# New orders for all five engines, new PSUM homes, and more zero products at the start of a fused attention and expert kernel

**Profiler page.** The page is one execution under the profiler, slowest core; times in us unless marked ns, Lnnn a source line. Parts: engine busy times, 40 slices in busy tenths (PEclk is TensorE's granted clock), DMA queues, the critical chain, the costliest instruction groups (busy, mean ns, idle before and its releaser), DMA issues.

```text
span 117.9 us, 2196 instructions; the slowest of 8 cores (115.9 to 117.9 us)
## 1 busy us (share of the span) xinstructions
PE 101.1 (86%) x741; PEld 64.5 (55%) x741; DVE 83.1 (70%) x219; ACT 62.3 (53%) x124; POOL 22.8 (19%) x51
## 2 busy tenths in 40 slices
PE   0396999886988899999999999799895898999980
PEld 0354774453545585554444456464573487878850
DVE  0244436768999798688989986954746457999881
ACT  4000559276993372598991025496571513999700
POOL 8722520000000220200003702029602002000050
PEclk9999999999999999999999999999999999999999
DMA  3899997999950000007044000131300000000004
GB/s 56 209 203 288 327 206 83 264 303 356 340 227 0 0 6 0 0 3 95 0 89 92 0 0 0 34 63 23 66 0 0 6 0 0 0 0 6 0 28 152
DMA packets 9551, 10.39 MB, mean 88 GB/s; under 512 B 6492, under 2 KB 7972, under 8 KB 9028
## 3 DMA queue, kind: packets, MB, share of 16 engines
q1 hardware_dynamic: 9444, 10.22, 33.7%
q10 hardware_dynamic: 96, 0.03, 0.1%
HBM read 8.39 MB, written 0.55 MB: 76 GB/s over the span
## 4 chain that ended last, share of the span: by engine, by line
PE 50%; DVE 29%; DMA 6%; issue 5%; ACT 4%; SPq 2%; POOL 1%; DVEq 0%; POOLq 0%
PE ps L1081 15%; PE ps L1343 6%; PE ps L1351 6%; PE ps L1344 6%; DMA x<-x 6%; DVE rl L1040 5%; DVE ew_s L1036 4%; DVE mx L884 4%; PE ps L1138 3%; DVE x L909 2%; DVE st L912 2%; DVE sfc L1000 2%; PE ps L1201 2%; ACT rdx L653 2%; PE ps L1315 2%
## 5 line engine op out<-in xcount | busy, mean ns | idle before, releaser
L487 POOL TENSOR_TENSOR rstd<-ve,neghalf 128x2 f32<-128x2 f32 x8 | 5.6, 698 | 51.9 <-DVE ve L854 51.9
L884 DVE TENSOR_REDUCE mx<-ps 128x8 bf16<-128x512 f32 x16 | 10.2, 679 | 4.4 <-PE ps L1081 4.4
L604 ACT ACTIVATE prob<-ps 128x512 f32<-128x512 f32 x16 | 8.3, 606 | 2.8 <-PE ps L1221 2.8
L566 ACT ACTIVATE xT<-ps 128x512 f32<-128x512 f32 x4 | 2.4, 598 | 13.5 <-PE ps L1138 13.4
L1343 PE MATMUL ps<-ewh,rh 128*128 128x512 f16 x24 | 9.1, 379 | 0.0
L1344 PE MATMUL ps<-ewl,rh 128*128 128x512 f16 x24 | 9.1, 379 | 0.0
L861 DVE TENSOR_SCALAR xn<-x,mv,rstd 128x256 f32<-128x256 f32 x16 | 6.0, 409 | 3.8 <-POOL rstd L487 3.8
L843 DVE BATCH_NORM_STATS2 st<-x 128x6 f32<-128x256 f32 x8 | 3.2, 422 | 7.9 <-DMA x<-x 7.6
L704 ACT ACTIVATE prob<-ps,cs 128x256 f32<-128x256 f32 x16 | 6.6, 467 | 4.0 <-PE ps L1406 4.0
L1138 PE MATMUL ps<-con_s,xn 128*128 128x128 f32 x32 | 6.1, 320 | 2.7 <-DVE xn L861 1.6
L1081 PE MATMUL ps<-wvo_s,att 128*128 128x256 f32 x32 | 7.8, 388 | 0.6 <-DVE att L898 0.6
(11 more groups left out here) (191 smaller groups left out, 245.2 us busy)
## 6 DMA issues: line engine op xcount, KB each, us to landing
ew_s<-ew SPq DMA_DIRECT2D x2, 1024.0 KB, 8.8
wvo_s<-wvo SPq DMA_DIRECT2D x2, 512.0 KB, 9.7
wfc_s<-wfc SPq DMA_DIRECT2D x1, 1024.0 KB, 11.8
wp_s<-wp SPq DMA_DIRECT2D x1, 1024.0 KB, 14.1
bst<-bias_lines SPq DMA_DIRECT2D x2, 320.0 KB, 6.6
x<-x SPq DMA_DIRECT2D x4, 128.0 KB, 4.2
wkq_s<-wkq SPq DMA_DIRECT2D x1, 512.0 KB, 12.4
out<-x SPq DMA_DIRECT2D x4, 128.0 KB, 1.8
```

The costliest lines, as they stand in the source:

```text
L604: act.activation(prob[l][:].rearrange("p (m r) t -> p m r t", m=KT)[:, :, r, cols(c)], psum(f"s{l}", c, r)[:].rearrange("p (m t) -> p m t" ...
L884: dve.tensor_reduce(dst, src, X, ALU.max).then_inc(emptied(f"m{l}{k}", c)[0], 1)
```

**Old kernel.**

- time, median of 3: 120.91 us (119.67 to 121.17)
- profiled execution: 119.7 us, span of its slowest core 117.9 us
- TensorE busy: 101.1 us (86%), 741 products
- VectorE busy: 83.1 us (70%)
- ScalarE busy: 62.3 us (53%)
- chain that ended last: PE 50%, DVE 29%, DMA 6%, issue 5%, ACT 4%
- granted clock of TensorE: 1.00 in nearly every stretch

**Task.**

```python
x = x + attention0(layernorm(x), ctx)      # T=512, S=64, 16 heads of 16, with a relative position bias
x = x + experts(layernorm(x))              # 8 experts, top 1: y = gate * (x @ W[argmax] + b[argmax])
x = x + attention1(layernorm(x), ctx)      # the same shapes, with bq, bk, bv, bo
x = x + ffn(layernorm(x))                  # the last stage:
#   h = bitlinear(x, w_fc) + gate * (x @ v.T @ fast_b.T @ u.T)
#   r = max(h, 0);  ffn = bitlinear(r * r, w_proj)
#   bitlinear(x, w) = x @ (tern(w) * mean|w|).T,  tern(w) = clip(round(w / mean|w|), -1, 1)
```

**Patch.** No piece of work is changed. The order of the pieces changes on all five engines, and most pieces get another PSUM bank. On the SP queue the four x tiles and the small side weights (`ls`) go out ahead of the constants (`lo`) and the key weights (`lk0`); the value weights (`lv0`) go out ahead of the bias tiles for the scores (`bt`), and `lp` ahead of `lk1`. FILL goes from 18 zero products to 22, and 13 of them are TensorE's first work, ahead of the side products (`sa`). The copy of the bias lines by VectorE (`bl`) comes behind the statistics of the last x tile (`n0a/1`). The diff, cut:

```diff
--- before.py
+++ after.py
@@ -91,11 +91,11 @@
 HOMES = {}
 for _text in """
-    bl 0 | ka0 1 | va0 7 | x0 2 3 | q0 4 6 | m00 1 1 | m01 7 2 | m02 2 7 | m03 0 1 | t0 7 3 | s0 3540 2064 | w0 5 7
...
+    bl 1 | ka0 3 | x0 2 4 | q0 5 6 | sa 0 | m01 3 6 | m03 1 7 | m00 2 2 | m02 7 3 | s0 4051 1704 | t0 2 6 | g0 6
...
@@ -103,40 +103,40 @@
             HOMES[_name, _c] = [int(digit) for digit in _digits]
 
 
-FILL = {("ka0", 0): 5, ("m01", 0): 1, ("s0", 0): 5, ("f1", 0): 4, ("s1", 0): 1, ("q1", 1): 1, ("l", 0): 2}
+FILL = {("x0", 0): 5, ("q0", 0): 2, ("sa", 0): 13, ("q0", 1): 1, ("f1", 0): 1}
 
 
 PROGRAMS = {
     "sp": """
-        xa/0 xb/0 lk0/0 xb/1 lc/0 xa/1 lo/0 lq0/0 ls/0 le0/0 bs/0 le1/0 bm/0 bt/0 lr/0 lv0/0 lf/0 lk1/0 lb/0 lv1/0
-        lp/0 tw/0 tf/0 tg/0 tx/0 tu/0 ya/0 yb/0 ya/1 yb/1
+        xa/0 xb/0 ls/0 xb/1 xa/1 lc/0 lo/0 lk0/0 lq0/0 le0/0 bs/0 le1/0 bm/0 lv0/0 bt/0 lf/0 lp/0 lk1/0 lb/0 lv1/0
+        lr/0 tf/0 tw/0 tg/0 tx/0 tu/0 ya/0 yb/0 ya/1 yb/1
     """,
     "pool": """
-        n0a/0 n0a/1 k00/0 k10/0 n1a/0 k01/0 n1a/1 n2b/0 k11/0 n2a/0 n2a/1 ub/0 ua/0 n2b/1 n3a/0 n3a/1 ya/0 yb/0
+        n0a/0 n0a/1 k10/0 k00/0 n1a/0 n1a/1 k11/0 k01/0 n2b/0 n2a/0 n2a/1 ub/0 ua/0 n2b/1 n3a/0 n3a/1 ya/0 yb/0
     """,
     "act": """
-        bl/0 x0/0 x0/1 k0/0 q0/0 es/0 q0/1 et/0 t0/0 z03/0 z02/0 z01/0 z00/0 we0/0 w0/0 t0/1 we1/0 d0/0 we2/0 z00/1
-        z01/1 z02/1 z03/1 v0/0 we3/0 w0/1 d0/1 v0/1 x1/0 sp/0 h/0 mk/0 g/0 x1/1 tw0/0 tw/0 tf0/0 tf1/0 mk/1 tw1/0
-        tf2/0 tf/0 g/1 h/1 tf3/0 tg/0 x2/0 q1/0 p1/0 tx/0 t1/0 x2/1 z10/0 z12/0 z11/0 z13/0 q1/1 p1/1 w1/0 d1/0 v1/0
...
+        bl/0 x0/0 k0/0 x0/1 q0/0 es/0 q0/1 et/0 t0/0 z00/0 z02/0 z03/0 z01/0 we0/0 w0/0 we1/0 we2/0 we3/0 d0/0 t0/1
+        z00/1 z01/1 z02/1 z03/1 v0/0 w0/1 sp/0 d0/1 v0/1 x1/0 tw0/0 tw1/0 tf0/0 tf1/0 mk/0 h/0 g/0 tw/0 x1/1 tf2/0
+        tf3/0 g/1 h/1 mk/1 tx/0 tf/0 x2/0 tg/0 q1/0 p1/0 t1/0 x2/1 z10/0 z11/0 z12/0 z13/0 q1/1 w1/0 d1/0 p1/1 t1/1
...
     """,
     "dve": """
-        n0t/0 n0s/0 n0a/0 bl/0 n0t/1 n0b/0 n0s/1 n0a/1 n0c/0 n0b/1 n0c/1 ka0/0 sa/0 q0/0 k0/0 m03/0 m01/0 m00/0 m02/0
-        q0/1 a0/0 m00/1 m01/1 g0/0 a1/0 m02/1 f0/0 m03/1 we0/0 d0/0 va0/0 sf/0 we1/0 we2/0 r0/0 we3/0 ob0/0 oa0/0
-        n1a/0 d0/1 n1b/0 n1c/0 g1/0 r0/1 ka1/0 x1/0 ob0/1 va1/0 g/0 oa0/1 oh/0 n1a/1 n1b/1 n1c/1 st/0 x1/1 xm/0 xn/0
-        gs/0 g/1 oh/1 b/0 ea0/0 xm/1 eb0/0 xn/1 eb1/0 gs/1 ea1/0 eb2/0 ea2/0 n2t/0 n2s/0 b/1 eb0/1 n2a/0 ea0/1 n2b/0
...
+        n0t/0 n0s/0 n0a/0 n0t/1 n0b/0 n0s/1 n0c/0 n0a/1 bl/0 n0b/1 n0c/1 ka0/0 sa/0 q0/0 m03/0 m00/0 q0/1 m01/0 k0/0
+        m02/0 a0/0 a1/0 g0/0 m02/1 m03/1 f0/0 m01/1 m00/1 va0/0 we0/0 we1/0 d0/0 we2/0 sf/0 g1/0 r0/0 we3/0 ob0/0
+        oa0/0 d0/1 n1a/0 n1b/0 n1c/0 r0/1 st/0 x1/0 oa0/1 va1/0 g/0 oh/0 ob0/1 n1a/1 xm/0 n1b/1 n1c/1 gs/0 xn/0 ka1/0
+        x1/1 b/0 ea0/0 g/1 oh/1 gs/1 eb0/0 xm/1 xn/1 b/1 ea1/0 eb1/0 eb2/0 n2t/0 ea2/0 n2s/0 ea0/1 n2a/0 n2b/0 n2c/0
...
         l/1 c2/0 c0/1 c2/1 c1/1 c3/1 ya/0 yb/0 ya/1 yb/1
     """,
     "pe": """
-        bl/0 ka0/0 x0/0 x0/1 q0/0 sa/0 q0/1 m01/0 m03/0 m00/0 m02/0 s0/0 t0/0 m00/1 m01/1 g0/0 z0/0 m02/1 m03/1 s0/1
-        f0/0 w0/0 t0/1 va0/0 d0/0 sb/1 z0/1 r0/0 v0/0 g1/0 w0/1 ob0/0 oa0/0 d0/1 v0/1 ka1/0 r0/1 x1/0 va1/0 ob0/1
-        oa0/1 g/0 eb0/0 ea0/0 h/0 mk/0 eb1/0 x1/1 ea1/0 b/0 g/1 eb2/0 ea2/0 mk/1 eb3/0 ea3/0 h/1 eb0/1 ea0/1 ea1/1
...
+        sa/0 bl/0 x0/0 ka0/0 x0/1 q0/0 q0/1 m02/0 m03/0 m00/0 m01/0 s0/0 t0/0 g0/0 z0/0 m02/1 m03/1 m00/1 m01/1 f0/0
+        w0/0 va0/0 s0/1 t0/1 d0/0 sb/1 z0/1 r0/0 g1/0 v0/0 w0/1 ob0/0 oa0/0 d0/1 v0/1 ka1/0 r0/1 va1/0 x1/0 oa0/1
+        ob0/1 g/0 ea1/0 eb0/0 h/0 mk/0 ea0/0 eb1/0 x1/1 b/0 ea2/0 g/1 eb2/0 ea3/0 mk/1 h/1 eb3/0 b/1 ea0/1 ea1/1
...
     """,
 }
 ORDERS = {e: [(w.split("/")[0], int(w.split("/")[1])) for w in text.split()] for e, text in PROGRAMS.items()}
```

More of the change, by code:

```diff
@@ L93 @@
 for _text in """
-    bl 0 | ka0 1 | va0 7 | x0 2 3 | q0 4 6 | m00 1 1 | m01 7 2 | m02 2 7 | m03 0 1 | t0 7 3 | s0 3540 2064 | w0 5 7
[L95 to L98, removed]
+    bl 1 | ka0 3 | x0 2 4 | q0 5 6 | sa 0 | m01 3 6 | m03 1 7 | m00 2 2 | m02 7 3 | s0 4051 1704 | t0 2 6 | g0 6
+    f0 4 | w0 5 6 | va0 3 | d0 5 0 | r0 2 5 | v0 5 4 | g1 3 | ob0 1 7 | oa0 7 1 | ka1 3 | x1 6 7 | va1 2 | g 0 3
+    eb0 5 5 | ea0 2 2 | h 6 2 | mk 1 1 | eb1 0 | ea1 4 | b 1 3 | eb2 7 1 | ea2 6 3 | x2 4 5 | q1 0 4 | f1 7
+    m13 4 5 | m10 2 3 | m12 5 2 | m11 6 1 | s1 3106 5013 | t1 2 2 | w1 7 7 | d1 0 5 | v1 6 4 | r1 7 3 | ob1 2 7
+    oa1 4 2 | sr 6 | x3 0 3 | l 1 7 | c0 0 4 | c1 4 3 | c2 5 1 | c3 6 6 | pb0 0 5 | pa0 2 7
 """.replace("\n", "|").split("|"):
@@ L120 @@
-        tf2/0 tf/0 g/1 h/1 tf3/0 tg/0 x2/0 q1/0 p1/0 tx/0 t1/0 x2/1 z10/0 z12/0 z11/0 z13/0 q1/1 p1/1 w1/0 d1/0 v1/0
-        t1/1 z11/1 z10/1 z13/1 z12/1 w1/1 d1/1 x3/0 v1/1 l/0 c0/0 x3/1 c1/0 c3/0 l/1 c2/0 c0/1 c2/1 c1/1 c3/1
+        bl/0 x0/0 k0/0 x0/1 q0/0 es/0 q0/1 et/0 t0/0 z00/0 z02/0 z03/0 z01/0 we0/0 w0/0 we1/0 we2/0 we3/0 d0/0 t0/1
+        z00/1 z01/1 z02/1 z03/1 v0/0 w0/1 sp/0 d0/1 v0/1 x1/0 tw0/0 tw1/0 tf0/0 tf1/0 mk/0 h/0 g/0 tw/0 x1/1 tf2/0
+        tf3/0 g/1 h/1 mk/1 tx/0 tf/0 x2/0 tg/0 q1/0 p1/0 t1/0 x2/1 z10/0 z11/0 z12/0 z13/0 q1/1 w1/0 d1/0 p1/1 t1/1
@@ L122 @@
+        v1/0 z11/1 z10/1 z13/1 z12/1 w1/1 x3/0 d1/1 v1/1 l/0 c0/0 x3/1 c1/0 c3/0 l/1 c2/0 c0/1 c2/1 c1/1 c3/1
     """,
     "dve": """
-        n0t/0 n0s/0 n0a/0 bl/0 n0t/1 n0b/0 n0s/1 n0a/1 n0c/0 n0b/1 n0c/1 ka0/0 sa/0 q0/0 k0/0 m03/0 m01/0 m00/0 m02/0
-        q0/1 a0/0 m00/1 m01/1 g0/0 a1/0 m02/1 f0/0 m03/1 we0/0 d0/0 va0/0 sf/0 we1/0 we2/0 r0/0 we3/0 ob0/0 oa0/0
-        n1a/0 d0/1 n1b/0 n1c/0 g1/0 r0/1 ka1/0 x1/0 ob0/1 va1/0 g/0 oa0/1 oh/0 n1a/1 n1b/1 n1c/1 st/0 x1/1 xm/0 xn/0
-        gs/0 g/1 oh/1 b/0 ea0/0 xm/1 eb0/0 xn/1 eb1/0 gs/1 ea1/0 eb2/0 ea2/0 n2t/0 n2s/0 b/1 eb0/1 n2a/0 ea0/1 n2b/0
@@ L128 @@
-        n2c/0 ea2/1 n2s/1 eb2/1 n2t/1 n2a/1 n2b/1 m13/0 m12/0 m11/0 m10/0 n2c/1 f1/0 m13/1 m10/1 d1/0 m11/1 m12/1
-        r1/0 ob1/0 oa1/0 n3a/0 sr/0 n3b/0 n3c/0 d1/1 x3/0 r1/1 ob1/1 oa1/1 n3a/1 l/0 n3b/1 n3c/1 c0/0 x3/1 c1/0 c3/0
+        n0t/0 n0s/0 n0a/0 n0t/1 n0b/0 n0s/1 n0c/0 n0a/1 bl/0 n0b/1 n0c/1 ka0/0 sa/0 q0/0 m03/0 m00/0 q0/1 m01/0 k0/0
+        m02/0 a0/0 a1/0 g0/0 m02/1 m03/1 f0/0 m01/1 m00/1 va0/0 we0/0 we1/0 d0/0 we2/0 sf/0 g1/0 r0/0 we3/0 ob0/0
+        oa0/0 d0/1 n1a/0 n1b/0 n1c/0 r0/1 st/0 x1/0 oa0/1 va1/0 g/0 oh/0 ob0/1 n1a/1 xm/0 n1b/1 n1c/1 gs/0 xn/0 ka1/0
@@ L130 @@
+        x1/1 b/0 ea0/0 g/1 oh/1 gs/1 eb0/0 xm/1 xn/1 b/1 ea1/0 eb1/0 eb2/0 n2t/0 ea2/0 n2s/0 ea0/1 n2a/0 n2b/0 n2c/0
+        eb0/1 ea2/1 n2s/1 eb2/1 n2t/1 n2a/1 n2b/1 m11/0 m10/0 m12/0 m13/0 n2c/1 f1/0 m12/1 m13/1 d1/0 m11/1 m10/1
+        r1/0 oa1/0 ob1/0 n3a/0 n3b/0 n3c/0 d1/1 x3/0 r1/1 sr/0 oa1/1 ob1/1 n3a/1 l/0 n3b/1 n3c/1 c0/0 x3/1 c1/0 c3/0
         l/1 c2/0 c0/1 c2/1 c1/1 c3/1 ya/0 yb/0 ya/1 yb/1
@@ L132 @@
     "pe": """
-        bl/0 ka0/0 x0/0 x0/1 q0/0 sa/0 q0/1 m01/0 m03/0 m00/0 m02/0 s0/0 t0/0 m00/1 m01/1 g0/0 z0/0 m02/1 m03/1 s0/1
-        f0/0 w0/0 t0/1 va0/0 d0/0 sb/1 z0/1 r0/0 v0/0 g1/0 w0/1 ob0/0 oa0/0 d0/1 v0/1 ka1/0 r0/1 x1/0 va1/0 ob0/1
-        oa0/1 g/0 eb0/0 ea0/0 h/0 mk/0 eb1/0 x1/1 ea1/0 b/0 g/1 eb2/0 ea2/0 mk/1 eb3/0 ea3/0 h/1 eb0/1 ea0/1 ea1/1
[L136 to L139, removed]
+        sa/0 bl/0 x0/0 ka0/0 x0/1 q0/0 q0/1 m02/0 m03/0 m00/0 m01/0 s0/0 t0/0 g0/0 z0/0 m02/1 m03/1 m00/1 m01/1 f0/0
+        w0/0 va0/0 s0/1 t0/1 d0/0 sb/1 z0/1 r0/0 g1/0 v0/0 w0/1 ob0/0 oa0/0 d0/1 v0/1 ka1/0 r0/1 va1/0 x1/0 oa0/1
+        ob0/1 g/0 ea1/0 eb0/0 h/0 mk/0 ea0/0 eb1/0 x1/1 b/0 ea2/0 g/1 eb2/0 ea3/0 mk/1 h/1 eb3/0 b/1 ea0/1 ea1/1
+        eb0/1 eb2/1 ea2/1 eb1/1 ea3/1 x2/0 eb3/1 q1/0 f1/0 m11/0 m10/0 m12/0 m13/0 s1/0 t1/0 x2/1 z1/0 q1/1 w1/0
+        m12/1 m13/1 m10/1 m11/1 d1/0 v1/0 r1/0 t1/1 s1/1 z1/1 oa1/0 ob1/0 sr/0 w1/1 x3/0 d1/1 v1/1 r1/1 l/0 oa1/1
+        ob1/1 c2/0 c0/0 i0/0 c1/0 x3/1 i1/0 c3/0 i2/0 i3/0 pa0/0 l/1 c2/1 pb0/0 c0/1 i0/1 i2/1 c1/1 c3/1 i1/1 i3/1
+        pa1/0 pb1/0 pb0/1 pa0/1 pa2/0 pb2/0 pa3/0 pa1/1 pb3/0 pa2/1 pa3/1 pb1/1 pb2/1 pb3/1
     """,
```

**Estimate beforehand.** Until about 18.5 us first loads, then half-pace TensorE were taken to bound the kernel; from 46 to 70 us, a fully busy TensorE. Savings of 2.8 + 1 + 0.65 less about 2.4 gave 2 us: 118.9 us, range 116.4 to 121.4.

**Outcome.** The kernel now needs 2.6% more time.

| | before | changed |
|---|---|---|
| time, median of 6 | 120.5 us (119.67 to 121.17) | 123.36 us (122.14 to 124.01) |
| profiled execution | 119.7 us | 122.59 us |
| spans of its eight cores | 115.9 to 117.9 us | 116.2 to 120.8 us |
| granted clock of its cores | 0.997 to 1.000 | 0.970 to 1.000 |
| TensorE busy, products | 101.1 us, 741 | 102.6 us, 744 |

The ratio is 1.0261, 95% interval 1.0205 to 1.0317. The forecast was 118.9 us. The zero products are 19 before, not 18, and 22 after: the three more are the three more products of the table.

A forecast was written before the change was run, and what follows sets the result against it.

The forecast's parts named there:

- Thirteen zero products from about 1.3 us put the fast pace ahead of the real work: Start of TensorE's work: queries save 1.0 us, transposes and keys some 0.8 us between them.
- That is up to 2.8 us at 18.5 us: Up to 18.5 us: faster early products, an earlier last x tile and moved side products save up to 2.8 us.
- VectorE should reach the attention product 1 to 2 us earlier: After the early part: expert scales before second scores and a freed weight sum bring VectorE there 1 to 2 us earlier.
- Their stores block the queue: Bias lines cast near 10 us: second half of expert weights and bias tiles start about 3 us later, costing early gain.
- Three of four zero products before the second layer go: 0.65 us: Before the second layer: taking out three of four zero products saves 0.65 us.
- The rival named, 122.5 us through late bias tiles: Second half's maxima: late bias tiles hold them to 25.5 us, all else waits, time 122.5 us; no separate chance given.

**Why the prediction was wrong.**

**The main cause is a fall of TensorE's clock behind waits that the change had left unfilled.** On its slowest core the changed kernel lets TensorE stand still in three places: 0.98 and 0.45 us behind the first zero products, 0.73, 1.27 and 1.70 us between 17.5 and 22.6 us, and 0.49 and 1.19 us between 73 and 76 us. The zero products that had kept it busy in the last two places were taken out or cut, and the new orders put no other work into the waits. Behind the second place the granted clock fell to 0.50, that is from 2.4 to 1.2 GHz, for 3 to 7 us, on seven of eight cores of the profiled execution; behind the third it fell on the slowest core alone, behind the first on none. With 28 zero products added in the three places, and every order, PSUM home and load of the change kept, the kernel took 119.51 us, 0.999 times the kernel before on the same chip (0.9955 to 1.0026), and each of the 64 core-runs behind this ratio (a core-run is one core in one execution) kept full clock, a mean of 0.994 or more; the change alone was at 1.0261, with 3 of 24 at full clock.

**What a fall costs.** A straight line through the 24 core-runs of the changed kernel (span against mean clock) gives 115.8 us plus 1.21 us for each hundredth of clock lost. The lowest clock of an execution was 0.953 to 0.970, so the slowest core took 121.4 us on average, where that of the kernel before took 117.9 us in its profiled execution. The difference, 3.5 us, is close to the 3.1 us that the ratio of 1.0261 makes of 120 us. A hundredth of a span of 120 us is 1.2 us, so on this line a lost clock cycle of TensorE costs its full time. The Trainium skill, "TensorE: Matmul & The Clock Gate", section "HAM oscillation — how this bites in real kernels", names the wait between bursts of products as what makes the clock fall again and again. The trace agrees that waits bring the falls, but where that page has one long wait on a load, core 3 had three between 17 and 23 us with little work between them, none above 1.70 us.

**"Thirteen zero products from about 1.3 us put the fast pace ahead of the real work": right.** Both query pieces took 1.89 us on the slowest core, against 3.03 and 1.99 us. What that is worth in the end is not settled: with the 13 products taken out the ratio was 1.0263, the same. And the burst ended before the loads were there: with zero products in the two later places only, five of eight cores of the profiled execution fell again at 11 to 12 us, ahead of the queries, behind waits of up to 2.07 us.

**"That is up to 2.8 us at 18.5 us", the gain ahead of the first maxima: too large.** The second query piece ended at 16.63 us on the slowest core, where it had ended at 18.50 us: 1.9 us. By the medians of the eight cores the maxima behind it began 1.5 us earlier. The queries themselves began at 12.80 us, only 0.21 us before the old 13.01 us: the key products (1.08 us), which had stood ahead of the wait for the constants, now stand behind it, and two zero products (0.43 us) stand ahead of the queries. The sum had neither.

**"VectorE should reach the attention product 1 to 2 us earlier": wrong, even at full clock.** The slowest core reached it at 37.14 us, against 35.69 us on the slowest core before. The core that kept its clock reached it at 33.82 us, but the cores before had reached it at 33.68 to 35.69 us, with a median of 34.3 us. With all three places filled, and every core at full clock, it was 34.10 to 35.41 us, with a median of 34.4 us: no gain.

**"Their stores block the queue", so that the second half of the expert weights and the bias tiles start about 3 us later: right for the weights, wrong for the tiles, and wrong on what a delay does.** The second expert weights went out at 11.59 us instead of 8.85 us, and ScalarE waited 2.31 us for them; the bias tiles were read back at 15.77 us instead of 15.18 us on the slowest core, and 1.2 us later by the medians of the eight cores. The maxima of the second half, which need them, began 0.7 us later by these medians. With VectorE's cast of the bias lines moved ahead, so that the weights went out 2 us earlier, the kernel still took 122.72 us (1.0226). The delay matters as a part of the still time of TensorE: the wait of 1.70 us is a wait for the expert maxima, which are made from these weights. Shortening that part alone leaves the clock falling.

**The step that failed most is that no cost was set against the zero products taken out.** "Three of four zero products before the second layer go: 0.65 us" counts them as time to be saved, and the six taken out at 18 to 21 us stand in no term at all; nor does a fall of the clock. Zero products cost little where TensorE would have waited anyway, and they hold the clock. The falls came where the six had stood, on seven of eight cores, and on the slowest core again at 78 us, where the others had been thinned. How much of the loss each of these two places carries was not run apart.

**The rival named, 122.5 us through late bias tiles,** came near the measured time with another mechanism. One core did wait 1.15 us for those tiles, but the maxima of the second half began at 21.34 to 23.91 us and on no core at 25.5 us, and in the run at 119.51 us the stores of the lines went out no earlier (10.52 us on its slowest core, 10.21 us on that of the changed kernel). That its time came so near is luck.

No run shows a gain of the orders themselves. At full clock the changed kernel's cores took 116.0 us, but that is three core-runs, against 116.8 us for the eight cores of the profiled execution before; with the zero products that hold the clock they took 116.8 us against 116.3 us before, on one chip. Why a fall costs less in the old orders stays open. With their six zero products at 18 to 21 us taken out, three of eight cores of the profiled execution fell, at clocks of 0.981 to 0.983, and the time was 1.0039 times that of before (0.9993 to 1.0085). Core-runs under full clock took 118.2 us there, those at full clock 117.0 us: 0.7 us for each hundredth of clock, against 1.2 us. On core 1 the product that spreads the expert scales then ran at 26.90 us instead of 26.42 us, although the clock had been at half for over 3 us. The old orders had other work in the waits, and fewer cores fell (15 of 64 core-runs); whether this explains the price was not run.

**What to carry to other kernels.**

Before a reorder of work that waits on other engines, read TensorE's busy share stretch by stretch: where it drops well below the rest, the clock is at stake for the microseconds behind it, and a zero product there is not waste. One in front of work that is ready is: with five such fewer, cores at full clock took 116.8 us and no longer 117.7 us. On eight cores the slowest decides, so a fall that comes by chance on each core is paid in nearly every execution; look at the spans against the granted clocks of all cores before reasoning from the chain of one. When a burst of zero products warms the clock up front, look at the wait between its end and the first real product: at 0.98 us no core fell here in one execution, and at 0.7 to 2.1 us five of eight fell in another.

**What the runs showed of the hardware that was not expected.**

- Several waits of 0.7 to 1.7 us with little work between them came before a fall of the clock: 1.15 us busy out of 3.50 us came before a fall, and 2.20 to 3.18 us out of 3.50 us, on the eight cores of the run with all three places filled, before none.
- The same program falls on some cores and not on others: in one execution of the changed kernel core 1 worked 1.51 us of 3.50 us between 18.5 and 22 us and kept 1.00, and core 0 worked 1.48 us and fell at 23.1 us. In the kernel before without six zero products, cores 1 and 7 both worked 1.95 us of these 3.50 us; core 1 fell and core 7 did not.
- With zero products in the two later places, five of eight cores fell at 11 to 12 us, where no core of the changed kernel had. Nothing ahead of that gap had been changed. With the bias lines cast earlier three of eight fell there too. It looks like chance from one execution to the next; this was not tried further.
- The granted clock of the records reads 1.00 at 5 to 8 us in the kernel before, where zero products took 0.46 us each, against 0.22 us later. The start at half pace is seen in durations alone.
